# Mixing matrices built by a 32-channel block transpose, with the loop unrolled and the task order changed, in an attention and feed-forward layer

## What was changed

GpSimd now writes only the 32 columns of each matrix row that lie in the row's own block of 32 channels (`near_heads`, 128x128 elements a chunk in place of 128x512). VectorE transposes every 32x32 block of that (`turn_near`), and GpSimd expands the result by a mask of four blocks to the four 128x128 transposed matrices in SBUF (`spread`, 128x512). TensorE's four transposes and ScalarE's copy fall away. The loop is written out, so all waits are on constants and the helper's increments are gone. Each engine's list has a new order and new lags; `spectrum` and `residual` of VectorE, for instance, go from the end of a step into the next one. Lags count steps of an engine's own list, so a lag that is lower by one at an engine with a list cut at another place need not mean an earlier start.

```diff
+NEAR = 32 // DH
+QUADS = 128 // 32
+
+
+T_FQ, T_FK, T_G, T_ID, T_NEAR, T_BLOCK, T_ROLL = 0, 128, 256, 320, 448, 452, 456
 T_COLS = T_ROLL + DH
 
-LAST_LAG = 6
-LOOP_FROM = (LAST_LAG + 3) // 2 * 2
-QUANT_AT, TRANSPOSE_AT = 0, 1
-assert LOOP_FROM < CHUNKS
+LAST_LAG = 9
...
-    t[:, T_MASK:T_MASK + 128] = c[:, None] // DH == c[None, :] // DH
+    t[:, T_NEAR:T_NEAR + NEAR] = c[:, None] // DH % NEAR == np.arange(NEAR)[None, :]
+    t[:, T_BLOCK:T_BLOCK + QUADS] = c[:, None] // 32 == np.arange(QUADS)[None, :]
...
-        return not isinstance(self.number, int) or self.number >= n
+        return self.number >= n
 
 
 class Step:
 
 
-    def __init__(self, step, i=None):
-        self.step, self.i = step, i
+    def __init__(self, step):
+        self.step = self.number = step
 
     def __call__(self, lag):
         c = self.step - lag
-        if self.i is not None:
-            return Chunk(self.i * 2 + c, c % 2, self.i + c // 2)
         return Chunk(c, c % 2, c // 2) if 0 <= c < CHUNKS else None
 
 
 def steps(engine, step):
 
 
-    for s in range(LOOP_FROM):
-        step(Step(s))
-    with engine.Fori(0, (CHUNKS - LOOP_FROM) // 2) as i:
-        for u in range(2):
-            step(Step(LOOP_FROM + u, i))
-    for s in range(CHUNKS, CHUNKS + LAST_LAG):
+    for s in range(CHUNKS + LAST_LAG):
         step(Step(s))
...
-        mix_s = sb("mix_s", [128, 2, NB, 128])
+        near_s, nearT_s = sb("near_s", [128, 2, NB, 32]), sb("nearT_s", [128, 2, NB, 32])
...
-        def wait_apart(engine, s, value):
-
-
-            engine.wait_ge(s, value)
-            if not isinstance(value, int):
-                engine.sem_inc(s_apart, 1)
...
-                wait_apart(sp, s_x2, c.number + 1)
+                sp.wait_ge(s_x2, c.number + 1)
...
-                if isinstance(c.number, int):
-                    return a[c.number]
-                return a[bass.ds(c.number, 1)].rearrange("c p t d -> p (c t) d")
+                return a[c.number]
 
             def step(at):
-                for task, lag in ((load_x, 0), (load_ctx, 0), (store, 6), (load_res, 2), (keep, 5)):
+                for task, lag in ((store, 9), (load_res, 3), (load_x, 0), (load_ctx, 0), (keep, 6)):
                     if c := at(lag):
                         task(c)
-                if at.step == 0:
-                    load_weights()
+                        if task is load_ctx and c.number == 0:
+                            load_weights()
...
-                wait_apart(pool, s_mv, c.number + 1)
+                pool.wait_ge(s_mv, c.number + 1)
...
-            def mix(c):
+            def near_heads(c):
 
                 pool.wait_ge(s_roll, c.number + 1)
                 if c.has(2):
-                    pool.wait_ge(s_mixT_ps, c.number - 1)
-                pool.tensor_tensor(mix_s[:, c.slot].rearrange("p b (h d) -> p b h d", d=DH),
-                                   roll_w[:, :, :].unsqueeze(2).broadcast_to([128, NB, HEADS, DH]),
-                                   head_mask.rearrange("p (h d) -> p h d", d=DH).unsqueeze(1).broadcast_to([128, NB, HEADS, DH]),
-                                   ALU.mult).then_inc(s_mix, 1)
+                    pool.wait_ge(s_nearT, c.number - 1)
+                pool.tensor_tensor(near_s[:, c.slot].rearrange("p b (h d) -> p b h d", d=DH),
+                                   roll_w[:, :, :].unsqueeze(2).broadcast_to([128, NB, NEAR, DH]),
+                                   near.unsqueeze(1).unsqueeze(3).broadcast_to([128, NB, NEAR, DH]),
+                                   ALU.mult).then_inc(s_near, 1)
+
+            def spread(c):
+
+                pool.wait_ge(s_nearT, c.number + 1)
+                if c.has(2):
+                    pool.wait_ge(s_mixed_ps, c.number - 1)
+                pool.tensor_tensor(mixT[:, c.slot].rearrange("p b (q n) -> p b q n", n=32),
+                                   nearT_s[:, c.slot].unsqueeze(2).broadcast_to([128, NB, QUADS, 32]),
+                                   quad.unsqueeze(1).unsqueeze(3).broadcast_to([128, NB, QUADS, 32]),
+                                   ALU.mult).then_inc(s_mixT, 1)
...
-                for task, lag in ((hit, 3), (hit_pairs, 3), (roll_sum, 3), (mix, 3), (variance2, 4), (root2, 4),
-                                  (norm2, 4), (variance1, 0), (root1, 0), (round_x, 4), (quant_x, 4), (norm1, 0),
-                                  (prob, 2)):
+                for task, lag in ((hit_pairs, 3), (roll_sum, 3), (near_heads, 3), (variance2, 4), (root2, 4),
+                                  (norm2, 4), (spread, 3), (round_x, 4), (variance1, 0), (quant_x, 4), (root1, 0),
+                                  (norm1, 0), (prob, 2), (hit, 2)):
...
+            def turn_near(c):
+                dve.wait_ge(s_near, c.number + 1)
+                if c.has(2):
+                    dve.wait_ge(s_mixT, c.number - 1)
+                vec.transpose(nearT_s[:, c.slot].rearrange("p b n -> p (b n)"),
+                              near_s[:, c.slot].rearrange("p b n -> p (b n)")).then_inc(s_nearT, 1)
...
-                for task, lag in ((stats2, 4), (moments2, 4), (stats1, 0), (conv_left_4, 5),
-                                  (moments1, 0), (conv_left_5, 5), (largest, 2), (conv_right_5, 5), (drop, 2),
-                                  (conv_right_4, 5), (peak1, 4), (finish, 6), (unit1, 4), (below, 2), (scale1, 4),
-                                  (lags, 2), (inv_below, 2), (grow, 2), (shift, 2), (same, 2), (peak2, 5), (total, 2),
-                                  (unit2, 5), (inv_total, 2), (scale2, 5), (spectrum, 1), (residual, 3)):
+                for task, lag in ((grow, 3), (same, 3), (total, 3), (inv_total, 3), (peak2, 6), (residual, 4),
+                                  (unit2, 6), (stats2, 4), (stats1, 0), (scale2, 6), (moments2, 4), (spectrum, 2),
+                                  (conv_left_4, 5), (turn_near, 3), (conv_right_4, 5), (conv_left_5, 5), (peak1, 4),
+                                  (conv_right_5, 5), (moments1, 0), (unit1, 4), (scale1, 4), (largest, 2),
+                                  (finish, 6), (drop, 2), (lags, 2), (below, 2), (inv_below, 2), (shift, 2)):
                     if c := at(lag):
                         task(c)
-                if at.step == QUANT_AT:
-                    weight_quant()
-                if at.step == TRANSPOSE_AT:
-                    weight_copies()
+                        if task is spectrum and c.number == 0:
+                            weight_copies()
+                        if task is moments1 and c.number == 0:
+                            weight_quant()
...
-            def mix_T(c):
-                act.wait_ge(s_mixT_ps, c.number + 1)
-                sc.copy(mixT[:, c.slot], bank3[:, :].rearrange("p (b n) -> p b n", b=NB)).then_inc(s_mixT, 1)
...
-                for task, lag in ((round_h, 6), (v, 2), (middle_tap_4, 5), (xc, 1), (middle_tap_5, 5), (hq_T, 6),
-                                  (q_k, 1), (silu_product, 5), (tanh_drop, 2), (silu, 5), (mix_T, 3), (q_spectrum, 1),
-                                  (mixed, 3), (xq_T, 4)):
+                for task, lag in ((xc, 0), (hq_T, 5), (silu_product, 4), (silu, 4), (tanh_drop, 1), (mixed, 2),
+                                  (q_k, 0), (xq_T, 3), (q_spectrum, 0), (middle_tap_4, 3), (round_h, 4), (v, 0),
+                                  (middle_tap_5, 3)):
...
 
-            def mix_T(c):
-                pe.wait_ge(s_mix, c.number + 1)
+            def mixed(c):
+
+
+
+                pe.wait_ge(s_mixT, c.number + 1)
                 if c.has(1):
                     pe.wait_ge(s_x2, c.number)
-                for b in range(NB):
-                    last = tr(bank3[:, b * 128:(b + 1) * 128], mix_s[:, c.slot, b], ident)
-                last.then_inc(s_mixT_ps, 1)
-
-            def mixed(c):
-
-
-
-                pe.wait_ge(s_mixT, c.number + 1)
                 for b in range(NB):
                     at = slice(b * L, (b + 1) * L)
                     by_side = mixT[:, c.slot, b].rearrange("p (h s d) -> p s d h", s=2, d=DH)
...
-                for task, lag in ((xc_T, 1), (hidden_5, 5), (corr, 2), (hq_T, 6), (q_and_k, 1), (mix_T, 3), (output, 6),
-                                  (dft, 1), (h_T, 5), (mixed, 3), (xq_T, 4), (values, 1), (project, 3), (hidden_4, 4),
-                                  (hidden_conv, 4)):
+                for task, lag in ((hq_T, 6), (corr, 2), (q_and_k, 1), (output, 6), (mixed, 3), (h_T, 5), (xq_T, 4),
+                                  (project, 3), (dft, 1), (hidden_4, 4), (hidden_5, 4), (values, 1), (hidden_conv, 4),
+                                  (xc_T, 0)):
                     if c := at(lag):
                         task(c)
-                if at.step == TRANSPOSE_AT:
-                    weight_transposes()
+                        if task is values and c.number == 0:
+                            weight_transposes()
```

(50 more changed lines are left out.)

## What the kernel has to compute

```python
# D = 128 channels = 16 heads of 8; B = 64 samples of L = 64 tokens
def xattn(queries, keys, values, wq, wk, wv, wo):        # called with layernorm(x), ctx, ctx
    Q, K, V = (queries @ wq), (keys @ wk), (values @ wv) # split in heads: (B, H, 8, L)
    corr = irfft(rfft(Q) * conj(rfft(K)), n=L)           # per channel, over the 64 tokens
    top_vals, top_idx = top_k(corr, 4)
    w = softmax(top_vals)
    t = arange(8)
    out = zeros_like(V)
    for i in range(4):
        gather_idx = (t[None, None, :] - top_idx[..., i]) % 8   # roll within the head
        out += w[..., i, None] * take_along_axis(V, gather_idx[..., None], axis=2)
    return out @ wo

def ffn(x, w1, conv_w, conv_b, w2):                      # called with layernorm(x)
    h = bit_linear(x, w1)                                # 8-bit activations, ternary weights, 128 -> 512
    h = silu(depthwise_conv1d(h, conv_w, conv_b))        # 3 taps over the tokens
    return bit_linear(h, w2)                             # 512 -> 128

x = x + xattn(layernorm(x), ctx, ctx, wq, wk, wv, wo)
x = x + ffn(layernorm(x), w1, conv_w, conv_b, w2)
```

## The kernel as it stood

| | |
|---|---|
| time, median of 3 runs | 218.83 us (216.96 to 219.36) |
| time of the profiled execution | 217.58 us |
| its span | 215.8 us |
| mean granted TensorE clock | 0.958 of full speed |

### One profiled run, no edit

One profiled execution on the slowest core, in us unless ns is written; L12 is line 12 of the kernel. 1 busy time (PEld: TensorE's weight loads), 2 busy tenths in 40 slices (PEclk: granted clock), 3 DMA queues, 4 the chain that ended last, 5 costly groups with the idle time before them and its releaser, 6 DMA issues.

```text
span 215.8 us, 5313 instructions
## 1 busy us (share of the span) xinstructions
PE 183.3 (85%) x1484; PEld 156.1 (72%) x1484; DVE 167.5 (78%) x754; ACT 134.8 (62%) x258; POOL 131.1 (61%) x312
## 2 busy tenths in 40 slices
PE   0588795969999999999999999999999968659632
PEld 0467684858888888888888888888888946546431
DVE  1658686478989898989899989998979898673531
ACT  0322443376868777777777787868686767573631
POOL 4133779837777778677868787778784647332000
PEclk9999999799999999999999999999999999995875
DMA  5702110200030303030303031303111020101010
GB/s 179 194 0 73 53 58 16 73 27 2 14 112 24 102 23 99 26 102 24 97 24 97 24 97 29 93 28 93 32 41 49 28 74 2 52 0 49 0 49 24
DMA packets 22177, 11.78 MB, mean 55 GB/s; under 512 B 2448, under 2 KB 21904, under 8 KB 22160
## 3 DMA queue, kind: packets, MB, share of 16 engines
q1 hardware_dynamic: 22160, 11.59, 18.5%
HBM read 7.39 MB, written 2.10 MB: 44 GB/s over the span
## 4 chain that ended last, share of the span: by engine, by line
PE 46%; DVE 21%; issue 10%; POOL 9%; ACT 8%; DMA 3%; DVEq 1%; SPq 0%; POOLq 0%; ACTq 0%
PE bank L883 7%; PE bank L898 7%; PE bank L812 5%; PE bank L838 4%; PE bank L909 3%; DVE am L631 3%; DVE y L611 3%; PE bank L800 3%; PE bank L822 3%; PE bank L866 2%; DVE res L650 2%; PE bank L925 2%; DVE y L604 2%; DVE top_i L506 2%; PE bank L875 2%
## 5 line engine op out<-in xcount | busy, mean ns | idle before, releaser
L604 DVE SCALAR_TENSOR_TENSOR y<-bank,taps,y 128x252 f32<-128x252 f32 x48 | 21.3, 475 | 11.9 <-ACT y L714 11.5
L749 ACT ACTIVATE hr<-bank,round_s,scale_s 128x512 f32<-128x512 f32 x32 | 23.2, 773 | 9.6 <-DVE scale_s L640 9.5
L714 ACT ACTIVATE y<-bank,conv_bias,taps 128x256 f32<-128x256 f32 x48 | 25.6, 574 | 4.5 <-PE bank L898 2.3
L883 PE MATMUL bank<-xqT,w1T 128*128 128x256 f32 x96 | 27.8, 401 | 0.5 <-ACT xqT L704 0.5
L334 POOL TENSOR_TENSOR rstd<-var,neg_half 128x2 f32<-128x2 f32 x32 | 22.8, 712 | 2.7
L898 PE MATMUL bank<-xqT,w1T_tap 128*128 128x256 f32 x96 | 24.2, 389 | 0.0
L909 PE MATMUL bank<-tab,h 128*128 128x128 f32 x128 | 18.2, 287 | 6.7 <-ACT h L736 4.9
L631 DVE TENSOR_REDUCE am<-bank 128x2 f32<-128x1024 f32 x16 | 19.4, 1214 | 4.4 <-PE bank L909 4.4
L909 PEld LDWEIGHTS bank<-tab,h 128*128 128x128 f32 x128 | 14.4, 146 | 11.4 <-ACT h L736 11.4
L402 POOL TENSOR_SCALAR xr<-xn,scale_s 128x128 f32<-128x128 f32 x32 | 11.6, 370 | 17.7 <-DVE scale_s L594 17.7
L755 ACT ACTIVATE hqT<-bank 128x1024 bf16<-128x1024 f16 x16 | 16.4, 1022 | 9.1 <-PE bank L917 9.1
(11 more groups left out here) (95 smaller groups left out, 459.7 us busy)
## 6 DMA issues: line engine op xcount, KB each, us to landing
x_in<-in_x SPq DMA_DIRECT2D x16, 128.0 KB, 2.3
ctx_in<-in_ctx SPq DMA_DIRECT2D x16, 128.0 KB, 2.3
x_res<-in_x SPq DMA_DIRECT2D x16, 128.0 KB, 2.4
x_late<-x SPq DMA_DIRECT2D x16, 128.0 KB, 2.1
result<-res SPq DMA_DIRECT2D x16, 128.0 KB, 1.9
w_in<-in_L_ffn_w SPq DMA_DIRECT2D x2, 256.0 KB, 3.7
tab<-in_table SPq DMA_DIRECT2D x1, 292.0 KB, 3.2
wq_s<-in_L_xattn_wq SPq DMA_DIRECT2D x1, 64.0 KB, 3.3
```

Of the source, the lines that this page charges most:

```text
L604: last = vec.scalar_tensor_tensor(y_v[:, :, 1:L], hid[:, :, 0:L - 1], taps[:, j, 0:1], y_v[:, :, 1:L], ALU.mult, ALU.add)
L714: last = sc.activation(y[:, c.slot, j], hid_tile(j), ACT.Identity, bias=conv_bias[:, j:j + 1], scale=taps[:, j, 1:2])
L749: last = sc.activation(hr[:, c.slot, t], bank67[:, t], ACT.Identity, bias=round_s[:, 0:1], scale=scale2_s[:, c.slot, t:t + 1])
L883: last = mm(hid_tile(j), w1T[:, j], xqT[:, c.slot, :, 1:L + 1], start=True, stop=True)
```

## A guess before measuring

TensorE bounds the full steps before the change and VectorE after it. From 218.8 us, 4.5 us for 11 full steps and 2 us for the two ends come off, 212.3; predicted 212 us, between 205 and 217.5.

## On the chip

Run time went down by 4.5%.

The changed kernel takes 208.49 us (median of 5, 206.27 to 209.06) against 218.43 us for the kernel before: a ratio of 0.955, 95% interval 0.950 to 0.959. Its profiled execution took 206.27 us, with a span of 204.5 us; the span before was 215.8 us. Now and then an execution of any of these kernels runs at a lower granted clock and takes some per cent longer (two of the four with the new mixing in the old lists, 221.82 and 222.27 us at 0.93, and four of the ten of the kernel with `corr` moved, its profiled one among them); the ratios leave these out, and the medians do not.

What follows compares the result with a forecast made beforehand.

Steps and rivals of the forecast that it cites:

- TensorE sets the step: Middle of the run, before the change: TensorE busy 41.58 of 42 us, about 10.6 us of work in a 10.71 us step.
- VectorE becomes the limit, at 10.3 us a step: Full steps after the change: VectorE, with a block transpose taken at 341 ns, needs 10.3 us, TensorE about 10.15.
- Full steps give 4.5 us: Middle of the run: a step falls by 0.4 us, over 11 full steps 4.5 us.
- The prediction's rival: Full steps: mixed values come late, TensorE idles 1 us a step, 11.15 us a step, 221.6 us; slower given 0.10.
- The loop's waits are part of the 0.4 us: Full steps: register waits and helper increments cost short gaps on nearly full engines, counted within the 0.4 us a step.
- The ends give 2 us: Filling and draining: the new order, residual and peak heading VectorE's list, saves about 2 us; the least certain term.
- the mixing's longer way: Serial stretch at the end: small product, block transpose, about 0.9 us, replace 0.44 us of transposes and a copy; next to nothing won.

## Afterwards

### Why the prediction was right, and where its sum was off

The prediction said 212 us, 205 to 217.5, faster; 208.49 us was measured, 9.9 us less than before where 6.8 were forecast. Its sum was 4.5 us from the full steps and 2 us from filling and draining; the first term came out with the wrong engine as the limit, the second was too small.

**Main cause.** The gain is neither the mixing's nor the order's alone. With the new mixing put into the old task lists, TensorE loses its four transposes (0.44 us a step) and the kernel does not get faster: span 215.4 us against 215.8, with a step of 10.63 us against 10.66 and TensorE busy 48.55 of 50 us. With the new lists and the old mixing it took 212.38 us, ratio 0.972, with a step of 10.60 us: here nearly all the gain is in filling and draining. Only with both does the step fall to 10.20 us, and the time to 208.49 us.

**TensorE sets the step: right.** It was busy 41.58 of 42 us before and 42.00 of 42 after. With the new lists, putting the transposes and their copy back brought the step from 10.20 to 10.60 us; 0.44 us was read from the trace before for the transposes.

**VectorE becomes the limit, at 10.3 us a step: wrong.** Two further block transposes a chunk on VectorE left the step at 10.19 us and the time at 207.53 us. The term was too large: the transpose was taken at 341 ns from a comparison of the same size, and holds VectorE for 0.22 us, and between 110 and 152 us VectorE is busy 40.44 of 42 us, 9.8 us of a step with the transpose in it, where 9.95 us of the step had been read before the change without it. The Trainium skill, "VectorE: DVE Perf Modes", section "The three transpose paths", gives 311 ns for 128x128 in bf16 and says that only 32x32 blocks are turned; the trace agrees in size, with 0.29 to 0.31 us for fp32 of the same shape.

**Full steps give 4.5 us: right in size, 4.7 measured, and partly by luck.** The forecast was 11 steps at 0.4 us, with VectorE as the limit; measured were 0.47 us in each of ten, with TensorE as the limit. They are made up of 0.15 us for the loop written out (10.66 to 10.51 us with the old lists), 0.09 us given back by the new lists (10.60 us with the old mixing) and 0.40 us for the mixing (10.20 us). The prediction took its term from the operations' durations alone, and these give it only with the new lists. What the prediction did not see is that in the old lists rings over several engines, from an operation back to the same operation of the next step, take as long as TensorE did. With the new mixing there, VectorE gives its scale to ScalarE, which rounds, copies the values and takes the middle tap (2.86 us), and VectorE, idle for 0.47 us ahead of the left tap, then has 7.78 us of its own list to the next scale: 10.64 us. The block transpose is in that list. A second ring, from TensorE's transposes of the silu's result through its list to ScalarE's copy of the rounded activations and the silu, had no slack either and was as long as the step. This is read from the timelines, and the runs narrow it down without proving it. Two moves in TensorE's list (the correlations behind the transposes of the rounded activations, the mixing ahead of the transposes of the silu's result) opened the second ring and left the step at 10.63 us and the time at 217.57 us (ratio 1.001), so that ring was not what held the step alone; VectorE still waited 0.3 to 0.5 us for ScalarE's middle tap there. Moving the block transpose on VectorE ahead of the left tap on top of that left 10.63 us again (ratio 1.003), because the correlations, which one of the two moves had put 0.44 us later, closed another ring, as long as the step, over GpSimd and TensorE. Which single move of the new lists frees the step stays open; local repairs of the old ones did not. In the new lists ScalarE takes the middle tap of two tiles ahead of the rounding, and VectorE's wait for a tap is 0.17 us. The prediction's rival, TensorE idle 1 us a step behind the longer way of the matrices, was not met in the changed kernel. With the expansion in the old lists and two statistics tasks of GpSimd moved behind its wait for a scale, the kernel did take 223.58 us, ratio 1.029, but TensorE did not wait for the matrices even there: its gaps were ahead of the transposes of the quantised activations and of the silu's result, 0.29 us a step each, and ahead of the output, 0.17 us.

**The loop's waits are part of the 0.4 us: right for the step, not for the time.** With the loop written out and nothing else the step fell by 0.15 us, but the kernel took 218.07 us against 218.06, as the drain grew by as much, from 51.6 to 53.3 us behind the eleventh output: in the 30 us from 165 us TensorE, busy 8.2, 8.1 and 7.6 us of each ten, was granted 0.93, 0.84 and 0.84 of its clock in place of 1.00, 1.00 and 0.95. These are stretches at 2.4 GHz with parts at 1.2. TensorE was busy 8.4, 7.5 and 7.5 us in the same stretches before, so its busy time alone does not tell them apart; why the clock fell there was not tried. Whether the 0.15 us are a gain of time with the new lists was not tried either, as the loop was never put back there.

**The ends give 2 us: the term that was too small, by a factor of two and a half or more.** By the profiled executions the changed kernel saves 4.0 us up to the first chunk's output and 2.6 us behind the eleventh's, 6.6 us in all; by the medians 5.2 us are left for the ends (9.9 less 4.7), since the profiled execution of the changed kernel was its fastest, 2.2 us under its median. The new lists with the old mixing give most of it: 2.4 and 2.1 us by the profiles, 5.1 by the medians (5.8 less 0.7 for the steps). What the mixing itself adds at the ends is not settled: 1.6 and 0.5 us by the profiles, nothing by the medians (212.38 to 208.49 us is 3.9 us, and the full steps are 4.0 of them). So the prediction's statement that the mixing's longer way is worth next to nothing there is not refuted. A part of the filling is the clock. In the chain of waits of the kernel before (start us, us, what), with the stretch it lies in:

```profile
...
37.40 0.85 PE bank L822 x2
38.25 0.85 PE bank L866 x4
39.11 1.59 PE bank L883 x4
```

```profile
...
35.00:40.00 5.00, 3.15 (x11) 2.80 (x12) 2.85 (x13) 0.77 (x3) 4.58 (x12) 0.70 0.00 2
```

The same groups take 0.43, 0.45 and 0.86 us in a full step. TensorE had stood 2.25 us for the quantised activations of the first chunk before that, and came back at 1.2 GHz (0.70 of full speed over the whole stretch). Those three groups cost 1.55 us more than at full clock (0.85 + 0.85 + 1.59 - 0.43 - 0.45 - 0.86). In the profiled execution of the changed kernel the wait there is 1.32 us, and the clock stays:

```profile
...
35.00:40.00 5.00, 5.00 (x31) 4.08 (x30) 3.69 (x14) 2.51 (x6) 4.23 (x12) 1.00 0.19 54
```

By one profiled execution each, this goes with the lists and not with the mixing: in the same stretch the clock was 1.00 with the new lists and the old mixing too, and 0.66 with the new mixing put into the old lists.

The prediction read the mean of the last 64 us and one serial stretch, and did not follow the chain through the filling, where this clock dip and the order of the first steps were to be seen.

### What to carry to other kernels

When the busiest engine is relieved, look for the ring that takes its place: start at an operation, follow who releases whom over the engines until the same operation of the next step, and add it up. Here such rings took 10.63 us a step in the old lists, where the step before was 10.66 us, and four transposes less bought nothing in the old lists; with the new ones they bought 0.40 us a step. Filling and draining were half the span of this pipeline of 16 chunks, so their chains are to be read as carefully as the full step. Work added to VectorE, which was busy 96% of the time, cost nothing here (207.53 us), as TensorE set the step without gaps. And before a difference of profiled executions is split over stages, compare each with the median of its kernel: here one was 2.2 us under it, as much as the share in question.

### What the runs showed of the hardware

- A broadcast product of 128x512 on GpSimd took 1.27 us with runs of 8 elements and a mask stored element by element, and 1.04 us with runs of 32 and one stored mask value for each run; which of the two differences counts was not tried.
- VectorE's transpose of sixteen 32x32 blocks in fp32 is recorded with 0.29 to 0.31 us, and the next operation starts 0.22 us after it.
- Waits against register values and the loop itself cost 0.15 us a step of 10.66 us, and nothing in the time, as the drain, at a lower granted clock, was longer by as much.
- A TensorE that is busy in every microsecond by the trace took 10.51 us a step in the old lists and 10.60 us in the new ones for the same matmuls. The Trainium skill, "Perfetto Trace Analysis", warns at its head that the busy time of matmuls is a bad metric of how close a kernel is to its roofline, since they are pipelined. These two runs agree: busy 50 of 50 us in both, and steps 0.09 us apart.
